# The last experts on their chosen rows only: rows scattered to DRAM by expert, products on tiles of 128 rows, results gathered back

## The edit

The routed part of the last experts leaves the 200 steps; only the shared expert's 3 tiles for each chunk stay in them (24 steps). For the routed part the batches form two shares of two batches (2048 tokens, 8192 chosen rows). VectorE and TensorE work out, for each token and each of its 4 choices, a place in a DRAM buffer that is sorted by expert (steps I, J), and for each tile of 128 places its expert and its first row (steps H, K). GpSimd scatters each token tile's 128 rows 4 times (steps U, 4 indirect DMAs each, 32 x 4 = 128 in all). Then 79 tiles of 128 rows are worked through for each share, as many as the worst routing may need: a tile is loaded from a row read from a table (T0), turned (T1), multiplied with its expert's 352 gate and up columns (T2), passed through SiLU and the product with up, turned again in two halves of 88 (T3), multiplied with the down weights in two halves (T4), and stored over its own rows. The routing weight is applied at the end: GpSimd gathers the 4 result rows of each token (steps A, 4 indirect DMAs each, 128 in all), and VectorE adds them up with their weights onto the shared expert's output. The shared expert's chunks 0 to 2 are worked before share 0, chunks 3 and 4 before share 1, chunks 5 to 7 after it. The DRAM buffers are set to zero during phase 0 by GpSimd's DMAs of 1 MB. In `order()` the numbers behind a step are lags in its own unit of time.

```diff
...
-ROUTED = (E0 * I0 // P, E1 * I1 // P)
-NT = (ROUTED[0], ROUTED[1] + -(-SH1 // P))
-HRING = (4, 5)
+NT = (E0 * I0 // P, -(-SH1 // P))
+HRING = (4, 4)
+HALF = I1 // 2
+CHOSEN = 4
+
+SHARES = ((0, 1), (2, 3))
+CAPS = tuple(len(bs) * SEQ for bs in SHARES)
+SHARE_TILES = tuple((CHOSEN * cap + E1 * (P - 1)) // P for cap in CAPS)
+SHARE_OF = [p for p, bs in enumerate(SHARES) for _ in bs]
+SHARE_AT = (0, SHARE_TILES[0], sum(SHARE_TILES))
+ZERO_ROWS = 16 * P
+SHARE_ROWS = tuple(-(-(E1 * cap + n * P) // ZERO_ROWS) * ZERO_ROWS for cap, n in zip(CAPS, SHARE_TILES))
+ZEROS = sum(SHARE_ROWS) // ZERO_ROWS
+SHARED_FIRST = ((0, 3), (3, 5), (5, 8))
+XGS, YTS = 6, 4
 LOOK = 2
-ROUTES = ((E0, 2, 1e-8), (E1, 4, 1e-20))
+ROUTES = ((E0, 2, 1e-8), (E1, CHOSEN, 1e-20))
...
-                for k in (c - 1, c):
-                    add(("B", m, k), (("G", m, b, final), 2), *([(("T", m, k - 1), 0)] if k else []))
-                    add(("T", m, k), (("B", m, k), 6))
+                if m == 0:
+                    for k in (c - 1, c):
+                        add(("B", m, k), (("G", m, b, final), 2), *([(("T", m, k - 1), 0)] if k else []))
+                        add(("T", m, k), (("B", m, k), 6))
+                    continue
+                add(("I", 1, b, 0), (("G", 1, b, final), 2))
+                add(("J", 1, b), (("I", 1, b, 0), 6), *([(("K", 1, b - 1), 0)] if b and SHARE_OF[b] > SHARE_OF[b - 1] else []))
+                add(("I", 1, b, 1), (("J", 1, b), 6))
+                for k in range(2, PARTS["I"]):
+                    add(("I", 1, b, k), (("I", 1, b, k - 1), 0))
+                for n in range(KT):
+                    add(("U", 1, b, n), (("I", 1, b, PARTS["I"] - 1), 6), *([(("U", 1, b, n - 1), 0)] if n else []))
+                if b == SHARES[SHARE_OF[b]][-1]:
+                    add(("H", 1, b), (("J", 1, b), 2))
+                    add(("K", 1, b), (("H", 1, b), 24))
...
+                add(("Y1", m, c), (("Y0", m, c), 6))
+                for q in range(CT):
+                    former = ("A", 1, c, q - 1) if q else ("A", 1, c - 1, CT - 1)
+                    add(("A", 1, c, q), (("T4", SHARE_AT[SHARE_OF[c // 2] + 1] - 1), 12), *([(former, 0)] if c or q else []),
+                        *([(("Y2", 1, c - 2, 0), 0)] if c >= 2 else []))
+                add(("Y2", m, c, 0), (("Y1", m, c), 8), (("A", 1, c, CT - 1), 50), *([(("Y2", m, c - 1, 5), 0)] if c else []))
...
+        for n, (c0, c1) in enumerate(((0, CHUNKS),) if m == 0 else SHARED_FIRST):
+            for i in range(NT[m] * c0 - LOOK, NT[m] * c1):
+                if i + LOOK < NT[m] * c1:
+                    c = (i + LOOK) // NT[m]
+                    until([(("W", 1, c), 8), (("T", 0, c), 6)] if m == 0 else [(("P1", 3, c), 8)])
+                    emit(("up", m, i + LOOK))
+                if i >= NT[m] * c0:
+                    if i >= 2 * NT[m] and i % NT[m] == 0:
+                        until([(("Y0", m, i // NT[m] - 2), 0)])
+                    emit(("down", m, i))
+                free[0] = max(free[0], now) + 3
+                background()
+                now += 7 if m == 0 else 11
+            if m and n < len(SHARES):
+                t0, t1 = SHARE_AT[n:n + 2]
+                until([(("Y0", 1, c1 - 1), 0), (("K", 1, SHARES[n][-1]), 8)] + [(("U", 1, b, KT - 1), 16) for b in SHARES[n]])
+                for j in range(t0, t0 + XGS):
+                    emit(("T0", j))
+                for i in range(t0 - 3, t1):
+                    for k, j in ((1, i + 3), (2, i + 2), (3, i + 1), (4, i)):
+                        if t0 <= j < t1:
+                            emit((f"T{k}", j))
+                            if k == 1 and j + XGS < t1:
+                                emit(("T0", j + XGS))
+                    free[0] = max(free[0], now) + 3
+                    background()
+                    now += 8
...
+                if kind == "up" and step[1:] == (1, 0):
+                    sp.wait_ge(summed, TB.runs[-1][5])
+                    sp.dma_start(DOWN, t_in["de"]).then_inc(down_in, 16)
+                if kind == "T0":
+                    j, (p, n) = step[1], share(step[1])
+                    if n == 0:
+                        sp.wait_ge(table_set, p + 1)
+                        sp.wait_ge(scored, len(TB.exps))
+                        for b in SHARES[p]:
+                            sp.wait_ge(scattered[b], 16 * KT * CHOSEN)
+                    if j >= XGS:
+                        sp.wait_ge(x_turned, j - XGS + 1)
+                    rows_of[j] = sp.value_load(TAB[0:1, p, 1, n:n + 1], min_val=0, max_val=SHARE_ROWS[p] - P)
+                    sp.dma_start(XG[j % XGS], XS[p][bass.ds(rows_of[j], P), :]).then_inc(xg_in[j % XGS], 16)
+                if kind == "T4":
+                    j, (p, n) = step[1], share(step[1])
+                    sp.wait_ge(yt_copied, j + 1)
+                    sp.dma_start(XS[p][bass.ds(rows_of.pop(j), P), :], YT[j % YTS]).then_inc(ys_out[j % YTS], 16)
...
+            def scatter(b, n):
+
+                p, t = SHARE_OF[b], b * KT + n
+                if n == 0:
+                    pool.wait_ge(index_set, b + 1)
+                for k in range(CHOSEN):
+                    pool.indirect_dma_start(XS[p][:, :], bass.IndirectOffsetOnAxis(IDX[:, t, k:k + 1], 0), XN3[:, t, :], None)\
+                        .then_inc(scattered[b], 16)
+
+            def gather(c, q):
+
+                p, t = SHARE_OF[c // 2], c * CT + q
+                if q == 0:
+                    if c >= 2:
+                        pool.wait_ge(combined, c - 1)
+                    for k in range(YTS):
+                        pool.wait_ge(ys_out[k], 16 * len(range(k, SHARE_AT[p + 1], YTS)))
+                for k in range(CHOSEN):
+                    pool.indirect_dma_start(GA[c % 2][:, q, k, :], None, XS[p][:, :], bass.IndirectOffsetOnAxis(IDX[:, t, k:k + 1], 0))\
+                        .then_inc(gathered[c], 16)
+
+            def zero(n):
+                p, n = (0, n) if n < SHARE_ROWS[0] // ZERO_ROWS else (1, n - SHARE_ROWS[0] // ZERO_ROWS)
+                rows = XS[p][n * ZERO_ROWS:(n + 1) * ZERO_ROWS, :].rearrange("(p r) c -> p (r c)", p=P)
+                pool.dma_start(rows, WT[:, 0:ZERO_ROWS]).then_inc(zeroed, 16)
...
-                if kind == "moe" and step[1] == 1 and step[2] + LOOK < NT[1] * CHUNKS:
-                    i = step[2] + LOOK
-                    c, j = divmod(i, NT[1])
-                    if j < ROUTED[1]:
-                        h = HB[:, i % HRING[1], :]
-                        pool.wait_ge(gated, i + 1)
-                        if j == 0:
-                            pool.wait_ge(emptied, BANK["T", 1, c])
-                        pool.tensor_tensor(h, h, WT[:, tokens(c)], ALU.mult).then_inc(hidden[1], 1)
+                    n, rest = divmod(step[2] - 40, 8)
+                    if rest == 0 and 0 <= n < ZEROS and step[1] == 0:
+                        if n == 0:
+                            pool.wait_ge(zeros_set, 1)
+                        zero(n)
+                    if step[2] == PHASES[1][0] - SLOTS[2]:
+                        pool.wait_ge(zeroed, 16 * ZEROS)
+                if kind == "U":
+                    scatter(step[2], step[3])
+                if kind == "A":
+                    gather(step[2], step[3])
...
+                if kind == "T1":
+                    j = step[1]
+                    act.wait_ge(x_turned, j + 1)
+                    if j >= 2:
+                        act.wait_ge(gu_done, j - 1)
+                    act.activation(XTT[j % 2], PS[:, j % 2, 0:P], ACT.Copy).then_inc(xt_copied, 1)
+                if kind == "T2":
+                    j = step[1]
+                    act.wait_ge(gu_done, j + 1)
+                    if j >= 2:
+                        act.wait_ge(h_turned, j - 1)
+                    act.activation(HE[j % 2], PS[:, 2 + j % 2, 0:I1], ACT.Silu).then_inc(silu_done, 1)
+                if kind == "T4":
+                    j = step[1]
+                    act.wait_ge(y_done, j + 1)
+                    if j >= YTS:
+                        act.wait_ge(ys_out[j % YTS], 16 * (j // YTS))
+                    act.activation(YT[j % YTS], PS[:, 6, 0:P], ACT.Copy).then_inc(yt_copied, 1)
...
+            def expert_rows(k, j):
+
+                p, n = share(j)
+                if k == 1:
+                    if n == 0:
+                        pe.wait_ge(gated, NT[1] * SHARED_FIRST[p][1])
+                        pe.wait_ge(y_copied[1], SHARED_FIRST[p][1])
+                        pe.wait_ge(table_set, p + 1)
+                    pe.wait_ge(xg_in[j % XGS], 16 * (j // XGS + 1))
+                    if j >= 2:
+                        pe.wait_ge(xt_copied, j - 1)
+                    pe.transpose(PS[:, j % 2, 0:P], XG[j % XGS], w["ident"][:, :]).then_inc(x_turned, 1)
+                if k == 2:
+                    expert_of[j] = pe.value_load(TAB[0:1, p, 0, n:n + 1], min_val=0, max_val=E1 - 1)
+                    pe.wait_ge(xt_copied, j + 1)
```

(109 more changed lines are left out.)

164 lines of the change are left out of this document (124 added, 40 removed).

## The computation

```python
# 16 experts of 176 hidden values, 4 chosen per token, out of 2 of 4 groups; a shared expert of 352
def _L1_ffn_ref(hidden_states, gate_w, gate_bias, gate_proj, up_proj, down_proj, shared_gate_w, shared_up_w, shared_down_w):
    ...
    x = hidden_states.reshape(-1, H)                     # 4096 x 128, x is the layer norm of the stream
    topk_idx, topk_w = _gate(x, gate_w, gate_bias)       # 4 experts and 4 weights of each token
    combine_w = (jax.nn.one_hot(topk_idx, E, dtype=x.dtype) * topk_w[..., None]).sum(1)
    g = jnp.einsum('th,eih->tei', x, gate_proj)          # all 16 experts for every token
    u = jnp.einsum('th,eih->tei', x, up_proj)
    act = jax.nn.silu(g) * u
    y = jnp.einsum('tei,ehi,te->th', act, down_proj, combine_w)
    sg = x @ shared_gate_w.T
    su = x @ shared_up_w.T
    y = y + jax.nn.silu(sg) * su @ shared_down_w.T
    return y.reshape(orig_shape)
```

## Baseline

| | before |
|---|---|
| time, median of 3 runs | 2146.51 us (2144.14 to 2147.01) |
| the profiled execution's own time | 2146.87 us |
| its span | 2145.1 us |
| PE busy | 1929.7 us, 90% |
| ACT busy | 1468.1 us, 68% |
| DVE busy | 898.8 us, 42% |
| POOL busy | 523.8 us, 24% |
| chain that ended last | PE 53%, ACT 24%, issue 11%, DVE 9%, DMA 1%, POOL 1% |

### Profiler output for the unedited kernel

One profiled execution on the slowest core, in us unless ns is written; L12 is line 12 of the kernel. 1 busy time (PEld: TensorE's weight loads), 2 busy tenths in 40 slices (PEclk: granted clock), 3 DMA queues, 4 the chain that ended last, 5 costly groups with the idle time before them and its releaser, 6 DMA issues.

```text
span 2145.1 us, 29616 instructions
## 1 busy us (share of the span) xinstructions
PE 1929.7 (90%) x11228; PEld 659.9 (31%) x11228; DVE 898.8 (42%) x2618; ACT 1468.1 (68%) x1437; POOL 523.8 (24%) x560
## 2 busy tenths in 40 slices
PE   4888898898888888889989987898899999999998
PEld 1222222222212121213434432233224444444443
DVE  4244443222201010102677773566566653444433
ACT  3999999999999999996444457898782222222221
POOL 1122121111100000000041324423324444444443
PEclk9999999999999999999999989999999999999999
DMA  4322222111111010100022223312500000000000
GB/s 125 102 64 61 58 61 53 43 51 44 50 31 29 25 31 25 29 23 1 0 85 77 74 68 126 110 61 90 182 17 0 0 5 5 5 5 5 6 0 10
DMA packets 84643, 98.67 MB, mean 46 GB/s; under 512 B 8800, under 2 KB 67424, under 8 KB 83808
## 3 DMA queue, kind: packets, MB, share of 16 engines
q1 hardware_dynamic: 84448, 96.06, 15.3%
HBM read 60.38 MB, written 35.65 MB: 45 GB/s over the span
## 4 chain that ended last, share of the span: by engine, by line
PE 53%; ACT 24%; issue 11%; DVE 9%; DMA 1%; POOL 1%; SPq 0%; DVEq 0%; ACTq 0%; POOLq 0%
ACT PR L692 23%; PE PS L903 12%; PE PS L867 10%; PE PS L886 8%; PE PS L887 8%; PE PS L847 5%; PE PS L881 4%; PE PS L788 2%; PE PS L948 2%; DMA QG<-q_rows 1%; DVE PR L1364 1%; DVE YN L1055 1%; DVE TMP L1047 1%; DVE OSB L1102 1%; PE PS L954 1%
## 5 line engine op out<-in xcount | busy, mean ns | idle before, releaser
L692 ACT ACTIVATE PR<-PS 128x1536 f32<-128x1536 f32 (+1 forms) x972 | 1195.3, 1407 | 73.4 <-PE PS L847 72.2
L867 PE MATMUL PS<-PR,VG 128*32 128x512 f32 (+3 forms) x5632 | 709.7, 583 | 20.8 <-POOL PR L654 11.4
L847 PE MATMUL PS<-QG,KG 32*128 32x512 bf16 (+4 forms) x2816 | 374.5, 375 | 129.7 <-ACT PR L692 100.7
L761 ACT ACTIVATE PR<-PS 128x512 f32<-128x512 f32 x200 | 119.3, 597 | 393.2 <-PE PS L887 393.2
L903 PE MATMUL PS<-PR,MW 128*128 128x512 f32 x656 | 337.6, 597 | 14.7 <-DVE PR L1364 14.7
L682 POOL TENSOR_TENSOR PR<-PR,WT 128x512 f32<-128x512 f32 x176 | 229.4, 1304 | 287.5 <-DVE PR L1366 287.4
L847 PEld LDWEIGHTS PS<-QG,KG 32*128 32x128 bf16 (+1 forms) x2816 | 94.7, 92 | 664.2 <-ACT PR L692 541.5
L1366 DVE TENSOR_TENSOR PR<-PR,PS 128x512 f32<-128x512 f32 x200 | 137.4, 687 | 272.7 <-ACT PR L761 270.8
L886 PE MATMUL PS<-MT,MW 128*128 128x512 f32 x400 | 204.6, 593 | 1.7 <-DVE OSB L1102 1.1
L1102 DVE COPY OSB<-PS 128x512 f32<-128x512 f32 x32 | 22.1, 692 | 437.2 <-PE PS L867 437.2
L887 PE MATMUL PS<-MT,MW 128*128 128x512 f32 x400 | 204.2, 592 | 0.0
(11 more groups left out here) (148 smaller groups left out, 1249.4 us busy)
## 6 DMA issues: line engine op xcount, KB each, us to landing
KG<-k_rows SPq DMA_DIRECT2D x64, 256.0 KB, 3.1
KG<-k_rows SPq DMA_DIRECT2D x32, 512.0 KB, 3.8
QG<-q_rows SPq DMA_DIRECT2D x64, 128.0 KB, 3.4
QG<-q_rows SPq DMA_DIRECT2D x32, 256.0 KB, 5.0
q_rows<-PT SPq DMA_DIRECT2D x16, 192.0 KB, 2.8
k_rows<-PT SPq DMA_DIRECT2D x16, 192.0 KB, 2.8
q_rows<-PT SPq DMA_DIRECT2D x24, 128.0 KB, 2.4
k_rows<-PT SPq DMA_DIRECT2D x24, 128.0 KB, 2.4
```

What stands on the lines that cost most here:

```text
L692: act.activation(PR[:, at:at + n, :], PS[:, bank:bank + n, :], ACT.Exp, scale=LAYERS[a].scale).then_inc(exped, 1)
L761: act.activation(h, PS[:, 2 * (i % 2), :], ACT.Silu).then_inc(act_done[1], 1)
L847: last = pe.matmul(PS[:, slot(e) + n, col:col + CHUNK - off], KG[k][r0:r0 + rows, h // L.hps, kt * P:(kt + 1) * P], QG[k][r0:r0 + rows, h ...
L867: last = pe.matmul(PS[32 * h:32 * h + 32, ACC, off:CHUNK], VG[:, v, kt, h, :], PR[:, (TB.at[u] + h) % RINGS[a], col:col + CHUNK - off], st ...
```

## Timing with the edit

Change in run time: -0.93%.

The change makes the kernel faster by one per cent: 2125.73 us, median of 4 runs (2123.29 to 2126.62), against 2146.76 us of the kernel before in the same session (4 runs). The ratio is 0.9907, 95% interval 0.9894 to 0.992. The profiled execution has a span of 2124.9 us, against 2145.1.

The account below looks back on a forecast made before the run. The last stage was taken as bound by TensorE; its 514 us of steps would become 62 + 316 + 47 + 7 + 15 = 447 us, 67 us less: 2080 us, 8 times in 10 between 2000 and 2155 us.

Parts of the forecast that it names:

- The old stage: Last stage: TensorE bounds it at 2.57 us a step, 200 steps 514 us; 176 go, 24 shared ones keep 62 us.
- A tile, 2.0 us, 316 us for 158: Routed tiles in the last stage: 1.6 us of TensorE plus 0.4 us each, 316 us added for 158 tiles.
- the bare products: TensorE's work in a tile: gate and up 0.59 us, three transposes 0.46, four 128-column passes 0.57, together 1.6 us.
- The 0.4 us that I added for handovers and background work: Each tile: register read of the expert number, handovers of eight small operations, blocking VectorE background work, estimated 0.4 us.
- The scatters ahead of the stage, 15 us: Attention 2: 64 or more scatters where GpSimd has 190 of 290 us free but its masks hold TensorE, 15 us added.
- The gathers at the end, 47 us and 7 for the last sum: After the last tile: 64 gathers at 1.1 us, 70 us, 9 shared steps hiding 23; last chunk's weighted sum adds 7.
- The zeros, nothing: Phase 0: setting the buffers to zero lies on idle queues and adds nothing.
- The side that I named as the strongest: Tiles and end: latencies not hidden, tile 2.6 us, indirect DMA 1.5 us; 568 us for 514, 2200 us; slower 0.16.

## Afterwards

### Why the prediction was right about the direction and wrong about the size

The forecast was 2080 us, 67 us less; measured were 2125.73 us, 21 us less. The main cause of the measured outcome is that the last experts' work on TensorE shrank, 200 steps of 2.57 us (524 us as run) becoming 306 us of tiles and 46 us of shared steps, while a single serial engine, GpSimd, gave most of it back: each indirect DMA takes 1.26 to 1.27 us of its queue, both ahead of that work and behind it. Without the 64 scatters that run during attention 2 the kernel took 2082.46 us in place of 2125.73; with half of the 64 gathers that follow the last tile it took 2085.18 us.

- **The old stage.** Bound by TensorE at 2.57 us a step: right. The 200 steps took 524 us where 2.57 us each make 514; the other 10 us are small products of the background between the steps and 1.7 us of waiting.
- **A tile, 2.0 us, 316 us for 158.** Right in sum: 306 us, 1.94 us a tile. In the steady part it was 1.64 us, as much as the bare products that I had at 1.6, but made otherwise: TensorE's passes make 1.46 us of it (0.11 us for a pass of 128 columns and not 0.14 or 0.15, 0.69 us for the gate and up product and not 0.59), and 0.17 us, in the main the read of the expert number into a register, stand between the turn and the gate and up product. The small operations hide. The 0.4 us that I added for handovers and background work was paid in good part by other means: 26 us in four stops, where VectorE adds up 16 blocks for 4.65 us ahead of a tile's product (and at the first of them waits 3.78 us for gathered rows before), and slower tiles behind idle stretches. That these come to what I added is luck.
- **The scatters ahead of the stage, 15 us.** This is the step that failed most. I saw that the masks hold TensorE and that GpSimd had 190 of 290 us free, and let the free time pay for the scatters. (I read that from a window of 1210 to 1500 us, which begins in the first experts; in attention 2 itself, 1266 to 1605 us, it was free for 229 of 339 us.) But GpSimd takes its steps in order, a scatter step of four calls takes 5 us, two steps 10, and the masks stand behind them; the free time doesn't help a mask that is due now. From 1400 us to the end of attention 2 TensorE waited 5.0 us for masks in the kernel before and 31.6 us in the kernel after. Within attention 2 the loss was 31.7 us against the kernel before. Leaving the scatters out gave back 43 us in all, 36.9 of them in attention 2, which then ran 5.3 us faster than in the kernel before, and 4.5 ahead of it, where no scatter had run. With memsets of the same length and no traffic in their place the time was 2128.52 us: the hold on the queue costs, not the traffic. The last exponential is 39.2 us later where I had counted 15: of the 24 us missed, 17 are lost in attention 2, and 7.5 are a lag ahead of it that no scatter makes; part of that lag is a difference between executions, and the rest, some 3 us, stays open.
- **The gathers at the end, 47 us and 7 for the last sum.** The mechanism was right, the size too small. A call takes 1.26 us, not 1.1 (81 us for 64, not 70), the first doesn't go before the last tile's row store has landed (2.9 us), and the last needs 1.6 us to land. After the last tile come 99.7 us where 11 us followed before: 89 us more, for 77 (70 and 7) in my sum. With 32 gathers in place of 64 these 99.7 us became 62.9. The 9 shared steps do hide beneath the gathers, as I had it.
- **Not in the sum: 21 us before share 0.** The old stage spread the last chunks' norm, projection and routing steps among its 200 products. Now there are 9 steps of shared work before the tiles, and the order puts the rest of the routing between them and the first tile; TensorE was busy for 7.0 of these 21 us, and it stands behind VectorE's steps (6.53 us for one norm). With the 64 scatters left out the 21 us are there unchanged, so they aren't a wait for the scattered rows; the rest of this is read from the timeline, and no run took it apart.
- **The zeros, nothing.** Right: with twice the zeros the kernel took 2125.3 us.

The misses add up: 24 us ahead of the stage, 21 before the tiles, 12 at the end and about 10 on shared steps and the way in, less 10 on the tiles and less 10 for the old steps' own excess, make 47 us, where 2125.73 - 2080 is 46. The 10 on shared steps and the way in are 46 us of shared steps outside the gathers for 39, and 7.9 us for 4.6.

The side that I named as the strongest, tiles of 2.6 us and indirect DMAs of 1.5, came true in neither number: they took 1.94 and 1.26 us.

The Trainium skill, DMA: Bandwidth & Descriptors, section "Latency and other measured facts", gives the first byte of a DMA issued through GpSimd's software at about 1 us, and puts it down to the emission there. No row here has the first byte; what the trace has beside it is the hold of the issuing engine, 0.96 us a call, which is near it, and 1.26 us from call to call. The same page of the Trainium skill, section "SWDGE vs HWDGE vs iDMA", says that the descriptors of such a DMA are built in software by GpSimd. The run with memsets, in which the time came back without any DMA of those scatters, fits that, as it is the engine's time that is used up; what the engine does in the 0.96 us no run here shows.

### What to carry to other kernels

Work that goes to an in-order engine with free time is free only if nobody waits for what stands behind it. Count what the longest block of the new work holds up, not the share of busy time; here 81 us of scatters, nearly all in a stretch where GpSimd had been two thirds idle, cost 43 us. The indirect DMAs of this kernel, all of 128 rows, cost 1.26 to 1.27 us a call at the issuing engine: put such calls where the others have work that doesn't need that engine, and remember that the last gathers of this kernel had nothing left to hide under but 9 shared steps. And when a stage is shortened, ask where the background work goes that it used to cover.

### What the runs showed of the hardware

- An indirect DMA of 128 rows of 512 bytes holds GpSimd for 0.96 us (gather) or 0.97 us (scatter), the medians of 128 calls each, with 0.30 us to the next call where nothing else stands between them. Scatter and gather have one price.
- TensorE came out of the idle stretch before share 0 at its lower clock. The windows of the kernel after, before share 0, its first nine tiles, and the steady part (the column before the last two is the granted clock):

```profile
1681.00:1702.40 21.40, 7.32 (x29) 5.71 (x28) 13.37 (x58) 2.79 (x4) 6.98 (x7) 0.56 0.05 16
1702.40:1717.90 15.50, 14.27 (x65) 9.15 (x65) 10.54 (x45) 7.51 (x25) 11.70 (x12) 0.84 0.35 107
...
1755.96:1834.51 78.55, 76.19 (x435) 53.60 (x433) 32.10 (x97) 36.73 (x144) 21.03 (x22) 1.00 0.34 100
```

In the waiting stretch the clock was granted at 0.56 of full speed, most of it at 1.2 GHz. Share 0's first gate and up product (L1088) took 1.53 us, in the steady part, at 2.4 GHz, it takes 0.85. The first tiles come 2.23, 1.82, 2.08 and 1.97 us apart for 1.64; by the fourth the products have their short times again, so not all of this is the clock. So this wait cost more than its own length. The Trainium skill, TensorE: Matmul & The Clock Gate, section "What's actually happening", puts it thus: "the default state is throttled, and activity releases the throttle"; the rows agree.

- The read of a tile's expert number into TensorE's register holds TensorE's queue for 0.30 us (median of 158). It starts while the products ahead of it still run, and so costs less than that in the steady part: of the tile's pitch of 1.64 us, 1.46 us are passes, and most of the other 0.17 us is what the read and the register instructions behind it leave uncovered.
